# Block diagonal tables spread on the chip by VectorE and ScalarE, with x and results issued by SyncE

## The edit

The DRAM tables now hold compact rows of 16x16 matrices, 1 KB per partition for 16 matrices. SyncE loads them into six small stage buffers with one DMA each. For copy units, VectorE spreads four matrices at a time into one of eight ring slots, by a product with a 0/1 block mask; for add units, ScalarE spreads 16 matrices into a ring slot in eight activations with the mask column as scale, two after each copy. SyncE issues the loads of x and the stores of results in the same program as the stage loads, and ScalarE issues no DMA. The B build loses its two mask products per grid; its scratch moves out of the buffer that the first pass fills, and each first-pass copy unit follows one step of the build. A ring slot's matrix is now contiguous, where it was interleaved by two. GpSimd's first tables are interleaved with its reorder of x.

```diff
+ADD_RING = 3
+COPY_UNITS = 8
+AHEAD = 2
+STAGED = 3
...
+LAYER = K * COMPACT
+PARTS = 4
...
+        def matrix(cols, g):
+            return cols[:, g * P:(g + 1) * P]
+        def blocks_of(x):
+            return x.rearrange("p (g b n) -> p g b n", b=G8, n=C)
+        def matrices(x):
+            return x.rearrange("p (g n) -> p g n", n=C)
...
+            def table_rows(by_time, at, layer, k):
+                start = (at * L + layer) * LAYER * (C if by_time else P) + k * COMPACT
+                return bass.AP(tensor=(table_a if by_time else table_b).tensor, offset=start,
+                               ap=([[0, G8], [LAYER, C]] if by_time else [[LAYER, P]]) + [[1, COMPACT]])
+            def stage_add(q):
+                tile, ph, k = q // (PHASES * K), q // K % PHASES, q % K
...
+                    sp.wait_ge(add_ready, q - STAGED + 1)
+                nc.sync.dma_start(add_stage[q % STAGED][:, :], table_rows(ph % 2 == 0, chunk if ph % 2 == 0 else st, ph, k)
+                                  ).then_inc(add_staged[q % STAGED], DMA)
...
+            def stage_copy(c):
+                i = c - K
+                tile, ph, k = i // (PHASES * K), i // K % PHASES, i % K
...
+                if c >= STAGED:
+                    sp.wait_ge(copy_ready, (c - STAGED + 1) * G16 // PER)
+                nc.sync.dma_start(copy_stage[c % STAGED][:, :],
+                                  table_rows(ph % 2 == 0, chunk if ph % 2 == 0 else st, (ph + 1) % L, k)
+                                  ).then_inc(copy_staged[c % STAGED], DMA)
...
+            def load_x(g):
+                row, h = dram_row(g // H), g % H
+                nc.sync.dma_start(x_plain[g % X_SLOTS][:, :], x_s[row][:, h * SLICE:(h + 1) * SLICE]
+                                  ).then_inc(x_in[g % X_SLOTS], DMA)
+            def next_x(tile, h):
+                g = x_part(tile, h)
+                if g + X_SLOTS < TILES * H:
+                    sp.wait_ge(copy_mm, copy_index(tile, PHASES - 1, (h + 1) * SH // PER))
+                    sp.wait_ge(paired, g + 1)
+                    load_x(g + X_SLOTS)
+            def store_out(tile, h):
+                g = tile * H + h
+                rows = out[dram_row(tile)].rearrange("p f -> (p f)").rearrange("(s p t) -> p s t", p=P, t=TC)
+                sp.wait_ge(added, add_index(tile, PHASES - 1, (h + 1) * SH // PER))
+                nc.sync.dma_start(rows[:, h * SH:(h + 1) * SH],
+                                  result[g % OUT_SLOTS][:, :].rearrange("p (s t) -> p s t", t=TC)
+                                  ).then_inc(stored[g % OUT_SLOTS], DMA)
...
+            for g in range(X_SLOTS):
+                load_x(g)
...
                 store_hard(j)
...
+                if j % PER == 0 and j > 0 and j // PER + STAGED - 1 < K:
+                    stage_copy(j // PER + STAGED - 1)
+                if j % 2 == 1:
+                    next_x(-1, j // 2)
+            for q in range(ADD_RING):
+                stage_add(q)
+            for c in range(K, K + STAGED):
+                stage_copy(c)
+            for q in range(ADD_RING, 5):
+                stage_add(q)
             for tile in range(TILES):
                 for ph in range(PHASES):
                     for k in range(K):
...
+                        i = add_chunk(tile, ph, k)
+                        if K + i + STAGED < TILES * PHASES * K:
+                            stage_copy(K + i + STAGED)
+                        if i + 5 < TILES * PHASES * K:
+                            stage_add(i + 5)
+                        if ph == PHASES - 1:
+                            for h in (2 * k, 2 * k + 1):
+                                store_out(tile, h)
+                                if tile + 1 < TILES:
+                                    next_x(tile, h)
+            for r in range(OUT_SLOTS):
+                sp.wait_ge(stored[r], len(range(r, TILES * H, OUT_SLOTS)) * DMA)
...
-                    pe.wait_ge(add_table_in[q % ADD_RING], (q // ADD_RING + 1) * QUADS * DMA)
+                    pe.wait_ge(add_ready, q + 1)
...
+                    last = nc.tensor.matmul(bank[:, i * P:(i + 1) * P], matrix(slot, i), x, start=True, stop=True)
...
             for j in range(HARD):
                 hard_unit(j)
...
+                copy_unit(-1, PHASES - 1, j)
             pe.wait_ge(hard_built, HARD)
             for tile in range(TILES):
                 for ph in range(PHASES):
...
+            def expand_add(q, part):
+                if part == 0:
+                    act.wait_ge(add_staged[q % STAGED], (q // STAGED + 1) * DMA)
+                    if q >= ADD_RING:
+                        act.wait_ge(add_mm, (q - ADD_RING + 1) * G16 // PER)
+                    elif q == 1:
+                        act.wait_ge(hard_ready, 3 * HARD)
+                wide = blocks_of(add_ring[q % ADD_RING][:, :])
+                for b in range(part * G8 // PARTS, (part + 1) * G8 // PARTS):
+                    last = nc.scalar.activation(wide[:, :, b], matrices(add_stage[q % STAGED][:, :]), ACT.Copy,
+                                                scale=block[:, b:b + 1])
+                if part == PARTS - 1:
+                    last.then_inc(add_ready, 1)
...
+            for u in range(UNITS):
+                copy_unit(-1, PHASES - 1, u)
+            for q in range(ADD_RING):
+                for part in range(PARTS):
+                    expand_add(q, part)
+            def expand_step(m):
+                expand_add(ADD_RING + m // PARTS, m % PARTS)
...
+                for ph in range(PHASES):
+                    if tile + 1 == TILES and ph + 1 == PHASES:
+                        break
                     for u in range(UNITS):
                         copy_unit(tile, ph, u)
...
+                        m = add_index(tile, ph, u) - 1
+                        if m >= 0:
+                            expand_step(m)
+            for m in range((TILES * PHASES - 1) * UNITS - 1, (TILES * PHASES * K - ADD_RING) * PARTS):
+                expand_step(m)
...
+            def expand_copy(n):
+                c = n * PER // G16
+                if n * PER % G16 == 0:
+                    dve.wait_ge(copy_staged[c % STAGED], (c // STAGED + 1) * DMA)
+                if n >= COPY_UNITS:
+                    dve.wait_ge(copy_mm, n - COPY_UNITS + 1)
+                part = matrices(copy_stage[c % STAGED][:, :])[:, n * PER % G16:n * PER % G16 + PER]
+                nc.vector.tensor_tensor(blocks_of(copy_ring[n % COPY_UNITS][:, :]),
+                                        part.unsqueeze(2).to_broadcast([P, PER, G8, C]),
+                                        block.unsqueeze(1).unsqueeze(3).to_broadcast([P, PER, G8, C]), ALU.mult
+                                        ).then_inc(copy_ready, 1)
...
                     expand_hard(j + 1)
                 build_hard(j)
+                expand_copy(j)
+            for n in range(UNITS, UNITS + AHEAD):
+                expand_copy(n)
             for tile in range(TILES):
                 for ph in range(PHASES):
                     for u in range(UNITS):
                         add_unit(tile, ph, u)
+                        n = copy_index(tile, ph, u) + AHEAD
+                        if n < TILES * PER_TILE:
+                            expand_copy(n)
```

More of the change, by code:

```diff
@@ L39 @@
 LAG = 3
-ADD_RING, COPY_RING = 3, 2
+ADD_RING = 3
+COPY_UNITS = 8
+AHEAD = 2
+STAGED = 3
 X_SLOTS, OUT_SLOTS = 4, 3
[L42 to L45, removed]
+COMPACT = G16 * C
+UNIT = PER * P
 TABLE = P * G16
[L47 to L51, removed]
+LAYER = K * COMPACT
+PARTS = 4
 DMA = 16
@@ L74, in build_program @@
         add_ring = [sb(f"add_ring{r}", TABLE) for r in range(ADD_RING)]
-        copy_ring = [sb(f"copy_ring{r}", TABLE) for r in range(COPY_RING)]
+        copy_ring = [sb(f"copy_ring{r}", UNIT) for r in range(COPY_UNITS)]
+        add_stage = [sb(f"add_stage{r}", COMPACT) for r in range(STAGED)]
+        copy_stage = [sb(f"copy_stage{r}", COMPACT) for r in range(STAGED)]
         x_plain = [sb(f"x_plain{r}", SLICE) for r in range(X_SLOTS)]
@@ L79, in build_program @@
         first = sb("first", (RANK + 1) * G16)
-        grid_a = sb("grid_a", 2 * RUN)
-        grid_b = sb("grid_b", RUN)
+        grid = sb("grid", COMPACT)
         w_eye = sb("w_eye", L * C)
         consts = sb("consts", 2 * G8 + 2 * C)
-        mask = sb("mask", 4 + 2)
         same_s8 = consts[:, 0:G8]
@@ L88, in build_program @@
         eye = consts[:, 2 * G8 + C:]
-        half_mask = mask[:, 4:6]
-        table_a = nc.dram_tensor("table_a", (CHUNKS * L * K * A_BLOCK,), F32, kind="Internal").ap()
-        table_b = nc.dram_tensor("table_b", (STILES * L * K * B_BLOCK,), F32, kind="Internal").ap()
+        table_a = nc.dram_tensor("table_a", (CHUNKS * L * C * LAYER,), F32, kind="Internal").ap()
+        table_b = nc.dram_tensor("table_b", (STILES * L * P * LAYER,), F32, kind="Internal").ap()
```

(205 more changed lines are left out.)

50 lines of the change are left out of this document (12 added, 38 removed).

## The computation

```python
x = inputs.reshape(b, g, m, t, s)          # g = 1, m = 16
wi = w + jnp.eye(m, dtype=w.dtype)
ret = jnp.einsum('BGMTS,GMN->BGNTS', x, wi)
hq = jnp.einsum('BGMTS,BTGIM->BGITS', x, qw1)       # I = 2
ret = ret + jnp.einsum('BGITS,BTGIM->BGMTS', hq, qw2)
hk = jnp.einsum('BGMTS,BSGIM->BGITS', x, kw1)
ret = ret + jnp.einsum('BGITS,BSGIM->BGMTS', hk, kw2)
ret = ret + jnp.einsum('BGMTS,BTGM->BGMTS', x, qdd)
ret = ret + jnp.einsum('BGMTS,BSGM->BGMTS', x, kdd)
```

## Where the time went without the edit

| what | value |
|---|---|
| time, median of 3 | 8538.97 us |
| profiled execution, its span | 8538.08 us, 8536.3 us |
| PE busy, with mean granted clock 0.973 | 7991.8 us, 94% |
| VectorE, ScalarE, GpSimd busy | 2964.0, 2455.7, 1190.3 us |
| PE idle ahead of L348 (add units), for add_ring<-table_b and <-table_a | 232.4, 114.1 us |
| VectorE add L534, 128x512, mean | 691 ns |
| queue q1 (tables): packets, MB, share of 16 engines | 2242840, 555.94, 29.6% |
| queue q10 (x, results): packets, MB, share | 606208, 536.94, 21.5% |
| landing of x_plain<-x_s, of out<-result, median | 5.0, 6.7 us |
| first matrix products of the main loop begin | 229.04 us |

### Its profile

One profiled execution on the slowest core, in us unless ns is written; L12 is line 12 of the kernel. 1 busy time (PEld: TensorE's weight loads), 2 busy tenths in 40 slices (PEclk: granted clock), 3 DMA queues, 4 the chain that ended last, 5 costly groups with the idle time before them and its releaser, 6 DMA issues.

```text
span 8536.3 us, 157223 instructions
## 1 busy us (share of the span) xinstructions
PE 7991.8 (94%) x65728; PEld 7940.4 (93%) x65728; DVE 2964.0 (35%) x4394; ACT 2455.7 (29%) x4102; POOL 1190.3 (14%) x1318
## 2 busy tenths in 40 slices
PE   4999999999999999999999999999999999999999
PEld 3999999999999999999999999999999999999999
DVE  6333333333333333333333333333333333333334
ACT  1322232222232222322223322223222223322222
POOL 2222212222111221112000000000000000000000
PEclk7999999999999999999999999999999999999999
DMA  4466654566545665456555455554455554455554
GB/s 146 113 155 161 155 145 117 140 162 160 149 115 123 156 156 145 114 127 159 142 146 130 98 132 144 142 143 115 100 142 146 144 144 111 105 143 141 145 136 105
DMA packets 2884045, 1163.77 MB, mean 136 GB/s; under 512 B 2271000, under 2 KB 2795800, under 8 KB 2883352
## 3 DMA queue, kind: packets, MB, share of 16 engines
q1 hardware_dynamic: 2242840, 555.94, 29.6%
q10 hardware_dynamic: 606208, 536.94, 21.5%
q0 software_dynamic: 34304, 60.85, 2.7%
HBM read 834.20 MB, written 318.77 MB: 135 GB/s over the span
## 4 chain that ended last, share of the span: by engine, by line
PE 77%; DMA 12%; SPq 9%; DVE 1%; issue 1%; DVEq 0%
PE add_psum L348 39%; PE copy_psum L373 38%; SPq L257 8%; DMA add_ring<-table_b 7%; DMA add_ring<-table_a 4%; DMA buf<-k_coef 1%; DMA copy_ring<-table_a 0%; DMA copy_ring<-table_b 0%; DVE buf L502 0%; DVE buf L518 0%; DVE buf L513 0%; DVE buf L522 0%; DVE buf L483 0%; DVE buf L476 0%; DVE buf L498 0%
## 5 line engine op out<-in xcount | busy, mean ns | idle before, releaser
L348 PE MATMUL add_psum<-buf,add_ring 128*128 128x128 f32 x32768 | 4554.7, 283 | 346.5 <-DMA add_ring<-table_b 232.4
L348 PEld LDWEIGHTS add_psum<-buf,add_ring 128*128 128x128 f32 x32768 | 4229.4, 200 | 373.8 <-DMA add_ring<-table_b 250.7
L420 ACT ACTIVATE buf<-copy_psum 128x512 f32<-128x512 f32 x4096 | 2445.3, 597 | 6039.8 <-PE copy_psum L373 6032.1
L534 DVE TENSOR_TENSOR buf<-add_psum,buf 128x512 f32<-128x512 f32 x3072 | 2123.3, 691 | 3950.9 <-PE add_psum L348 3950.9
L373 PE MATMUL copy_psum<-buf,copy_ring 128*128 128x128 f32 x24576 | 3379.6, 281 | 54.6 <-DMA copy_ring<-table_a 54.4
L373 PEld LDWEIGHTS copy_psum<-buf,copy_ring 128*128 128x128 f32 x24576 | 3146.6, 198 | 61.4 <-DMA copy_ring<-table_a 61.3
L643 POOL COPY buf<-x_plain 128x1024 f32<-128x1024 f32 x512 | 578.9, 1131 | 6607.3 <-PE add_psum L348 6489.8
L373 PE MATMUL copy_psum<-x_plain,copy_ring 128*128 128x128 f32 x8192 | 1157.9, 289 | 118.9 <-DMA copy_ring<-table_b 118.1
L539 DVE TENSOR_TENSOR result<-add_psum,buf 128x512 f32<-128x512 f32 x1024 | 705.6, 691 | 1549.0 <-PE add_psum L348 1407.4
L373 PEld LDWEIGHTS copy_psum<-x_plain,copy_ring 128*128 128x128 f32 x8192 | 1083.4, 204 | 124.3 <-DMA copy_ring<-table_b 123.9
L571 POOL TENSOR_TENSOR second<-second,first 128x512 f32<-128x512 f32 x80 | 85.0, 1062 | 460.6 <-DMA first<-q_coef 378.8
(11 more groups left out here) (30 smaller groups left out, 230.2 us busy)
## 6 DMA issues: line engine op xcount, KB each, us to landing
x_plain<-x_s ACTq DMA_DIRECT2D x512, 512.0 KB, 5.0
out<-result ACTq DMA_DIRECT2D x512, 512.0 KB, 6.7
copy_ring<-table_b SPq DMA_DIRECT2D x2048, 64.0 KB, 2.4
add_ring<-table_a SPq DMA_DIRECT2D x2048, 64.0 KB, 2.3
copy_ring<-table_a SPq DMA_DIRECT2D x2048, 64.0 KB, 2.3
add_ring<-table_b SPq DMA_DIRECT2D x2048, 64.0 KB, 2.4
table_a<-grid_a POOLq DMA_DIRECT2D x128, 256.0 KB, 5.2
second<-q_second POOLq DMA_DIRECT2D x64, 256.0 KB, 5.4
```

Of the source, the lines that this page charges most:

```text
L348: last = nc.tensor.matmul(bank[:, i * P:(i + 1) * P], stationary(slot, (u * PER + i) % G16), x, start=True, stop=True)
L420: nc.scalar.activation(region(a if ph % 2 == 0 or ph == PHASES - 1 else 1 - a, ph % 2 == 0, u), bank_view(copy_psum[n % BANKS], ph % 2 == ...
L534: nc.vector.tensor_tensor(old, bank_view(bank, ph % 2 == 0), old, ALU.add).then_inc(added, 1)
```

## Expected

The prediction took TensorE to bound three of a tile's four phases, with the fourth waiting for add tables. From 8539 us it subtracted 535 for the fourth phase and 25 at the start: 7980 us, between 7890 and 8160.

## Measured

Run time went down by 11.2%.

The changed kernel takes 7588.15 us (median of 4 runs, 7586.64 to 7595.33) against 8540.83 us before on the same chip: a ratio of 0.8884, 95% interval 0.8869 to 0.8900.

The account below looks back on a forecast made before the run.

Parts of the forecast that it names:

- the whole excess on the fourth phase: Fourth phase of each tile, where x is read and results written: 19.2 us too long, 595 us in 31 tiles.
- 25 at the start: Before the main loop: dropping mask products and overlapping the first pass with the build saves 25 us.
- 535 in the waits: Fourth phases: halved table bytes in 1 KB runs shrink the 595 us excess by about 535.
- The residue in the fourth phase: Fourth phase after the change: about 65 us of DMA against TensorE's 60.3; 2 us lost per tile, 60 in all.
- the line through two rows: ScalarE's 256-element spreads: near 0.38 us each, by the line through 597 ns and 1898 ns.
- The feared case: ScalarE's 16-element runs cost 0.76 us each, a pair 2.12 us; ends near 8890 us; slower given 0.04.

## Looking back

### Why the prediction was wrong

The forecast was 7980 us, faster, with 7890 to 8160 as the range; 7588 us was measured. The direction held; the size failed at one step. About 600 us of the gain come from table loads that no longer crowd the DMA engines while x and results move, and 338 us from a quicker read of TensorE's stationary matrices, which the forecast left out.

**The step that failed: TensorE's pace was taken as fixed.** A tile runs through four phases, one per layer. The forecast read 60.34 us for a phase in which TensorE never idles, and kept it; its sum has no term for a change of that time. The changed kernel's phases take 57.2 to 58.0 us, because its ring slots hold each 128x128 stationary matrix as 128 contiguous columns, where the old slots interleaved two matrices, so that TensorE read each with a step of two elements (8 bytes). With that step alone put back, the changed kernel's phase is 60.3 us again and its time 7925.7 us, 338 us slower. With the step taken out of the kernel before, and nothing else changed, its clean phases (those in which TensorE never idles) take 57.25 and 57.98 us with the old DMA traffic, and the kernel 8333.2 us. The granted clock was 1.00 (2.4 GHz) in the clean windows of either kernel, so the pace isn't a matter of the clock. The diff showed the new read plainly, and "TensorE is busy all the time" was read as "TensorE can't get faster". Of the 392 us between forecast and measurement, 338 are this step; the changed kernel with the old step, 7925.7 us, lies inside the range.

**The larger part of the gain was forecast rightly in its cause, not in its place.** The forecast put the whole excess on the fourth phase, 79.5 us instead of 60.3, with TensorE waiting for add tables. The kernel before loses in two phases, not one. Between these two ends of phases in its chain lie the fourth phase and the first of the next tile:

```profile
6949.52 3.77 PE copy_psum L373 x32
...
7088.42 3.77 PE copy_psum L373 x32
```

That is 138.9 us, against 120.65 for two clean phases; over 28 tiles the mean is 140.9 (a tile's 261.6 less 120.65), 20.3 too long. And TensorE's waits for tables make only 13.5 us a tile of it (381.1 us in 28.3 tiles). The other 6.8 are not idle time. In windows around the next fourth phase, each with waits in it, the granted clock was below 1:

```profile
7220.00:7240.00 20.00, 18.15 (x141) 17.96 (x140) 6.22 (x9) 4.84 (x9) 5.61 (x5) 0.91 1.05 288
...
7280.00:7300.00 20.00, 16.86 (x128) 16.48 (x128) 5.69 (x9) 4.33 (x8) 0.00 (x0) 0.91 0.66 173
```

So TensorE ran at 1.2 GHz for a part of them, which accounts for at least some of the 6.8. Over the whole execution the granted clock was 0.973 before and 0.997 after, which is up to 208 us of the gain (0.027 x 8536 less 0.003 x 7587), some of it before the main loop. The forecast had no term for the clock; its loss fell away with the waits.

What caused the loss is that table loads shared saturated DMA engines with x and results. With half of the bytes of each table load left out, and all else as before, the two phases took 124.5 us instead of 140.9 and the kernel 8034.7 us, 491 us less than the kernel before beside it; 13 of them are an earlier main loop (216.3 us instead of 229.0). The whole change with the old step in TensorE's read saves 8526.1 - 7925.7 = 600 us: about 14 at the start (the main loop begins at 215.1 us instead of 229.0) and about 586 in the waits and the clock that went with them. The forecast had 25 at the start and 535 in the waits.

**The residue in the fourth phase was set too high.** The forecast took 292 GB/s from the old share of the queue that moved x and results, 65 us for the 18.9 MB, and 2 us lost per tile. The changed kernel's windows there show 318 to 324 GB/s, which makes 58 to 59 us, and with the old step in the read a tile took 241.6 us, 0.3 us more than four clean phases. A rate read off a queue that shares engines with 256-byte packets was no bound for the mix without most of them.

**ScalarE's spread cost more than the line through two rows gave, and it didn't matter.** 499 ns were measured where 380 were estimated; a pair of units (one add unit and one copy unit) then needs at most 0.596 + 2 x 0.499 = 1.59 us on ScalarE, still under the 1.79 us that TensorE now takes (57.2/32). The rows behind the estimate have an immediate scale; the spread's scale is a column of the mask. The Trainium skill, "ScalarE: Activation LUTs", section "What ACT_TABLE_LOAD costs", gives 186 ns plus 0.833 ns an element, and about 93 ns more for each scale or bias that is a pointer operand; an estimate by that page for 256 elements is 492 ns, and this trace agrees with its 499. VectorE's product took 730 ns, not 683, and 0.689 + 0.730 = 1.42 us fits as well. The feared case put a spread at 0.76 us; by the sum above spreading could slow the changed kernel from about 0.60 us on ((1.79 - 0.596)/2). Its price was also added up slightly wrong: 0.23 us over 4064 pairs on top of 7980 us makes 8915, not 8890.

### What to carry to other kernels

An engine that is busy all the time can still be made faster: check how a changed layout is read, the stationary operand above all, before its duration per instruction is carried over. A pace gained is worth its full size only where the engine sets the time: the contiguous read was worth 338 us after the DMA stalls were gone and 193 us before. A stall can cost more than its idle time: of the 20.3 us that a tile lost here, 13.5 were waits, and the granted clock was lower around them. And when a stretch is held by DMA, count all bytes in that stretch, since halving one stream (the tables) freed the waits that showed on it while the others stayed as they were.

### What the runs showed of the hardware that was not expected

Reading a float32 stationary matrix with a step of two elements costs TensorE 60.3 us instead of 57.2 to 58.0 us a phase of 512 records, about 4 to 5%, at the same clock; it shows in the changed kernel and in the kernel before alike. The Trainium skill, "SBUF — State Buffer", section "Door 1: The DMA port swizzle", says in a note that a read keeps full bandwidth while it has two hits or more in a 16-byte line, and that four float32 values are how far one can step for free. A step of two float32 has two hits in each line and was not free here, so the measurement decides; why it costs isn't shown.

With contiguous matrices the pace also differs between phases (57.2 or 58.0 us), which with the step of two it hardly does (60.30 and 60.35 us). The phases alternate between two reads of x, one in adjacent pairs of elements and one with a step of two, which is a candidate; what sets the 0.7 us wasn't tried.
